# A retention and feed-forward layer: how the first sequence's weights reach and leave the on-chip ring

**Profile.** How to read it: one execution, slowest core, us unless ns; L and a number is a source line. 1 busy time by engine, 2 the same in 40 slices (tenths; PEclk the granted TensorE clock), 3 DMA queues, 4 the chain that set the end, 5 groups by cost and what they waited for, 6 DMA issues and landing times.

```text
span 3038.0 us, 51652 instructions; the slowest of 8 cores (2997.0 to 3038.0 us)
## 1 busy us (share of the span) xinstructions
PE 2883.1 (95%) x16840; PEld 1452.2 (48%) x16840; DVE 1937.6 (64%) x3500; ACT 706.1 (23%) x1175; POOL 972.7 (32%) x1019
## 2 busy tenths in 40 slices
PE   6899898779999999999999999999999999999999
PEld 3565343334456654444446664444445665444444
DVE  5776563157747677767656767775764767665664
ACT  2122231023102233203302223302310223311320
POOL 4442203023303434334311444433331343431320
PEclk9889999889999999999999999999999999999999
DMA  8886977984770024665573014576477002465455
GB/s 265 175 153 123 220 250 208 261 241 160 246 255 29 3 84 174 229 210 194 197 255 122 29 38 143 183 249 209 155 247 240 2 19 93 146 207 195 146 187 191
DMA packets 147841, 511.23 MB, mean 168 GB/s; under 512 B 41728, under 2 KB 48256, under 8 KB 126848
## 3 DMA queue, kind: packets, MB, share of 16 engines
q1 hardware_dynamic: 86624, 417.62, 41.6%
q0 software_dynamic: 50208, 53.61, 8.2%
q10 hardware_dynamic: 10752, 36.70, 3.8%
HBM read 452.19 MB, written 97.52 MB: 181 GB/s over the span
## 4 chain that ended last, share of the span: by engine, by line
PE 81%; DVE 7%; DMA 7%; issue 3%; POOL 1%; DVEq 0%; ACT 0%; SPq 0%; ACTq 0%; POOLq 0%
PE pb L1652 29%; PE pb L1852 22%; PE pb L1547 14%; PE pb L1538 7%; DMA s_n<-sb_sums 5%; PE pb L1742 3%; DMA s_gs<-sb_sums 2%; PE pb L1593 1%; PE pb L1609 1%; DVE sb_sc L1313 1%; DVE sb_ha L1333 1%; PE pb L1556 1%; PE pb L1566 1%; PE pb L1582 1%; DVE sb_st L1006 1%
## 5 line engine op out<-in xcount | busy, mean ns | idle before, releaser
L1652 PE MATMUL pb<-sb_xn,sb_ring 128*128 128x512 bf16 x2688 | 609.0, 379 | 0.0
L1652 PE MATMUL pb<-sb_sums,sb_ring 128*128 128x512 bf16 x2016 | 464.9, 380 | 54.0 <-DVE sb_ha L1333 32.5
L1652 PEld LDWEIGHTS pb<-sb_xn,sb_ring 128*128 128x128 bf16 x2688 | 262.7, 98 | 317.2 <-issue 1.4
L761 POOL TENSOR_TENSOR sb_sc<-sb_sc 128x512 f32<-128x512 f32 x168 | 213.4, 1271 | 441.1 <-DVE sb_sc L1297 440.8
L1652 PEld LDWEIGHTS pb<-sb_sums,sb_ring 128*128 128x128 bf16 x2016 | 191.7, 98 | 305.8 <-issue 87.3
L1852 PE MATMUL pb<-sb_ring,sb_ha 128*128 128x512 bf16 x1344 | 311.8, 379 | 0.2
L705 POOL TENSOR_TENSOR sb_ha<-sb_ha 128x384 bf16<-128x384 f32 x128 | 127.9, 999 | 552.5 <-DVE sb_ha L1095 552.4
L1852 PE MATMUL pb<-sb_ring,sb_sums 128*128 128x512 bf16 x1344 | 293.5, 379 | 0.0
L1095 DVE SCALAR_TENSOR_TENSOR sb_ha<-sb_ha,sb_g,pb 128x128 f32<-128x128 f32 x512 | 176.8, 345 | 173.5 <-PE pb L1566 132.0
L1206 DVE SCALAR_TENSOR_TENSOR sb_xt<-pb,sb_xt 128x512 f32<-128x512 f32 x212 | 139.8, 687 | 188.8 <-PE pb L1852 184.9
L1297 DVE TENSOR_TENSOR sb_sc<-pb,sb_sc 128x512 f32<-128x512 f32 x168 | 116.1, 691 | 212.3 <-PE pb L1652 211.1
(11 more groups left out here) (135 smaller groups left out, 3933.5 us busy)
## 6 DMA issues: line engine op xcount, KB each, us to landing
sb_ring<-s_gs SPq DMA_DIRECT2D x168, 896.0 KB, 6.3
sb_ring<-s_n SPq DMA_DIRECT2D x98, 1024.0 KB, 6.6
sb_xt<-xq SPq DMA_DIRECT2D x76, 512.0 KB, 6.9
sb_xt<-x SPq DMA_DIRECT2D x50, 512.0 KB, 9.9
out<-sb_xt POOLq DMA_DIRECT2D x48, 512.0 KB, 7.1
s_gs<-sb_sums ACTq DMA_DIRECT2D x24, 896.0 KB, 10.0
sb_ring<-s_d SPq DMA_DIRECT2D x16, 1024.0 KB, 15.4
s_gu<-wgu POOLq DMA_DIRECT2D x12, 1024.0 KB, 38.4
```

The source lines that it names most:

```text
L761: e.tensor_tensor(low[unit], mix[unit], snap[unit][j % 2], ALU.subtract).then_inc(p_ev, 1)
L1652: m = e.matmul(pb[b][:], wt[:, o:o + 128], x[:, 512 * kc:512 * (kc + 1)], start=k < 2 and kc == 0, stop=k > 4 and kc == 3, skip_group_chec ...
```

**Starting point.**

| what | value |
|---|---|
| three runs | 3044.59, 3052.37, 3207.67 us (median 3052.37) |
| the profiled execution: its time, its span | 3039.5 us, 3038.0 us (core 5, the slowest) |
| spans of the eight cores | 2997.0 to 3038.0 us |
| PE busy | 2883.1 us (95%) |
| DVE / POOL / ACT busy | 1937.6 (64%) / 972.7 (32%) / 706.1 us (23%) |
| DMA | 511.23 MB, mean 168 GB/s |
| PE busy of 300 to 400 us, granted clock, DMA share | 87.14 us, 0.95, 0.98 |
| PE busy of 500 to 600 us, granted clock, DMA share | 75.38 us, 0.88, 0.85 |
| PE busy of 600 to 700 us, granted clock, DMA share | 77.22 us, 0.88, 0.78 |
| PE busy of 1000 to 1100 us, granted clock, DMA share | 100.00 us, 1.00, 0.09 |

**Computes.**

```python
xn = layernorm(x)                       # x: (32, 2048, 1024) f32, over the last axis
q, k, v = xn @ wq.T, xn @ wk.T, xn @ wv.T      # 16 heads of 64
y = (q @ k^T * D) @ v                   # D[i, j] = gamma_head ** (i - j), causal
y = (y - mean) * rsqrt(var + 1e-5)      # per head group, over time and head width
y = (y * gn_w + gn_b) @ wo.T
wg, wu, wd = (w.astype(f32) / 127 for w in (w_gate, w_up, w_down))   # int32 weights, hidden 3072
f = (silu(xn @ wg.T) * (xn @ wu.T)) @ wd.T
out = x + y + f
```

**Change tried.** It has five parts, of which all but the last act on pair 0 or on what it stores.

1. Gate-up slots 4, 6, 8 and 10 are no longer cast into DRAM and loaded; POOL issues one casting DMA from the int32 weights straight into the ring slot, when that slot is released.
2. The second chunk of pair 0 takes its down slots in the order 4, 5, 6, 7, 0, 1, 2, 3, and uses slots 4 to 7 as the first chunk left them in the ring: 12 loads of down slots in place of 16.
3. Of the seven block forms of a down slot only the five sums are formed and stored, on DVE alone and contiguously by slot (1.25 MB), through three buffers in place of two; the two that were negated copies are read from `s_d`. The signs of the others and of the final adds are turned to match. Pairs 1 to 7 load a down slot as four pieces of 2 KB per partition, where it was one of 8 KB.
4. The columns of the down weights are laid out by block. The waits between pair 0 and pair 1 follow the new buffers.
5. The aside on PE, and its wait, stand behind the sixth product (tile) and only in the steps that have one: w or j in 2, 7, 11 for even pairs, 9 for odd ones.

```diff
+D_ORDER = ((0, 1, 2, 3, 4, 5, 6, 7), (4, 5, 6, 7, 0, 1, 2, 3))
+COMBINED = ((0, 2, 4, 6), (5, 7, 1, 3))
+N_AT = {q: n for n, q in enumerate(COMBINED[0] + COMBINED[1])}
+N_BUF = (0, 1, 0, 1, 2, 0, 1, 2)
+DIRECT = (4, 6, 8, 10)
+ASIDES = ((2, 7, 11), (9,))
...
-                out += [("d", ch, q) for ch in range(2) for q in range(8)]
+                out += [("d", 0, q) for q in range(8)] + [("d", 1, q) for q in range(4)]
...
+        for q in range(4, 8):
+            slot_of[("d", 1, q)], landed[("d", 1, q)] = slot_of[("d", 0, q)], landed[("d", 0, q)]
...
+                    if k in N_COL:
+                        src = dram["s_n"][4 * h:4 * h + 4, :, 1024 * N_COL[k]:1024 * N_COL[k] + 1024]
+                    else:
+                        o = 3072 if k == 0 else 0
+                        src = dram["s_d"][4 * h:4 * h + 4, :, o:o + 1024]
...
+            def direct(w):
+                i = loads.index(("gu", 0, w))
+                wait_released(e, loads[i - R])
+                e.dma_start(out=ring[i % R][:].rearrange("p (a n) -> p a n", a=4),
+                            in_=dram["wgu"][w].rearrange("p (a n) -> p a n", a=4)).then_inc(staged_gu[w], 16)
...
-            def negate(ch, q):
-                n = N_AT[q]
-                e.wait_ge(*landed[("d", ch, q)])
-                wait_n_out(e, n)
-                e.activation(n_out(n, 0), d_block(ch, q, 1, 1), AF.Copy, scale=-1.0).then_inc(na_ev, 1)
-                e.activation(n_out(n, 3), d_block(ch, q, 0, 0), AF.Copy, scale=-1.0).then_inc(na_ev, 1)
...
-                e.tensor_add(n_out(n, 4), b11, b22).then_inc(nv_ev, 1)
-                e.tensor_add(n_out(n, 5), b11, b12).then_inc(nv_ev, 1)
-                e.tensor_add(n_out(n, 6), b21, b22).then_inc(nv_ev, 1)
+                e.tensor_sub(n_out(n, 1), b22, b12).then_inc(nv_ev, 1)
+                e.tensor_sub(n_out(n, 2), b11, b21).then_inc(nv_ev, 1)
+                for k, x, y in ((4, b11, b22), (5, b11, b12), (6, b21, b22)):
+                    e.scalar_tensor_tensor(n_out(n, k), x, -1.0, y, ALU.mult, ALU.subtract).then_inc(nv_ev, 1)
...
-                        for q in (1, 3, 5, 6):
-                            combine(1, q)
+                        combine(1, 5)
+                        combine(1, 7)
+                        e.wait_ge(gs_st[2], 128)
                         x_sums_late(1)
-                        combine(1, 7)
-                        e.wait_ge(n_st[0], 80)
+                        combine(1, 1)
                         x_sums_early(1)
+                        combine(1, 3)
...
-                            elif tile == 1 and w > 0:
+                            elif tile == 5 and w in ASIDES[0]:
                                 e.wait_ge(h_ev, 4 * w)
                                 l_done += aside(P, w)
...
-                            elif i == 1 and j > 0:
+                            elif i == 5 and j in ASIDES[P % 2]:
                                 e.wait_ge(h_ev, h_at(P, j - 1, 3))
                                 l_done += aside(P, j)
```

More of the change, by code:

```diff
@@ L28 @@
 BEFORE = (None, None, 0, 1, 3, 2, 5)
-COMBINED = ((0, 2, 4), (1, 3, 5, 6, 7))
-N_AT = {q: n for n, q in enumerate((0, 2, 4, 1, 3, 5, 6, 7))}
-N_BUF = (0, 0, 0, 1, 0, 1, 0, 1)
+D_ORDER = ((0, 1, 2, 3, 4, 5, 6, 7), (4, 5, 6, 7, 0, 1, 2, 3))
+COMBINED = ((0, 2, 4, 6), (5, 7, 1, 3))
+N_AT = {q: n for n, q in enumerate(COMBINED[0] + COMBINED[1])}
+N_BUF = (0, 1, 0, 1, 2, 0, 1, 2)
+N_ALL = (48, 96, 32)
+N_COL = {1: 0, 2: 1, 4: 2, 5: 3, 6: 4}
+DIRECT = (4, 6, 8, 10)
+STAGED = tuple(w for w in range(12) if w not in DIRECT)
 LAST_ORDER = ((0, 1, 2, 3, 4, 5, 6, 7), (4, 5, 6, 7, 0, 1, 2, 3))
@@ L185, in build_nc @@
     dram["out"] = nc.dram_tensor("out", [BSEQ * NC4, 4, 128, C], F32, kind="ExternalOutput").ap()
-    for nm, n in (("s_a", 6), ("s_gu", NW), ("s_d", 8), ("s_n", 14)):
+    for nm, n in (("s_a", 6), ("s_gu", len(STAGED)), ("s_d", 8)):
         dram[nm] = nc.dram_tensor(nm, [n, 128, 4096], BF16, kind="Internal").ap()
+    dram["s_n"] = nc.dram_tensor("s_n", [8, 128, 5120], BF16, kind="Internal").ap()
     dram["s_gs"] = nc.dram_tensor("s_gs", [2 * NW, 128, 512 * NB], BF16, kind="Internal").ap()
@@ L255, in build_nc @@
         staged_d = [sem(f"staged_d{i}") for i in range(8)]
-        n_st = [sem(f"n_st{i}") for i in range(2)]
+        n_st = [sem(f"n_st{i}") for i in range(3)]
         gs_st = [sem(f"gs_st{i}") for i in range(3)]
@@ L262, in build_nc @@
         done_of = {"g": g_pe, "u": u_pe}
-        v_ev, t_ev, y_ev, g_ev, cast_a, na_ev, a_ev, b_ev, ca_ev = (
-            sem(n) for n in ("v_ev", "t_ev", "y_ev", "g_ev", "cast_a", "na_ev", "a_ev", "b_ev", "ca_ev"))
+        v_ev, t_ev, y_ev, g_ev, cast_a, a_ev, b_ev, ca_ev = (
+            sem(n) for n in ("v_ev", "t_ev", "y_ev", "g_ev", "cast_a", "a_ev", "b_ev", "ca_ev"))
         q_ev, k_ev, s_ev, st_ev, bn_ev, h_ev, d_ev, ln_v, gn_v, z_ev, x_ev, f_ev, m_ev, cv_ev, xcv = (
@@ L278, in build_nc @@
             slot_of[key] = i % R
-            if i >= 3:
+            if key[0] == "gu" and key[2] in DIRECT:
+                landed[key] = (staged_gu[key[2]], 16)
+            elif i >= 3:
                 filled[i % R] += 16
                 landed[key] = (ring_in[i % R], filled[i % R])
+        for q in range(4, 8):
+            slot_of[("d", 1, q)], landed[("d", 1, q)] = slot_of[("d", 0, q)], landed[("d", 0, q)]
         xjobs = [xt_jobs(b) for b in range(4)]
@@ L327, in d_block, with n_parts @@
             slot = ring[slot_of[("d", ch, q)]]
-            return slot[:].rearrange("p (j a c n) -> p j a c n", j=2, a=2, c=2)[:, :, a, c, :]
-        def n_buf(n):
-            return sums[:, 0:7168] if N_BUF[n] == 0 else ht(8, 14)
+            return slot[:, 1024 * (2 * a + c):1024 * (2 * a + c + 1)]
+        def n_parts(n):
+            if N_BUF[n] == 1:
+                return (xn[:, 4096:8192], sums[:, 5120:6144])
+            return (sums[:, 0:5120],) if N_BUF[n] == 0 else (ht(8, 10),)
         def n_out(n, k):
-            return n_buf(n)[:, 1024 * k:1024 * (k + 1)].rearrange("p (j n) -> p j n", j=2)
+            i = N_COL[k]
+            t = n_parts(n)
+            return t[1] if N_BUF[n] == 1 and i == 4 else t[0][:, 1024 * i:1024 * (i + 1)]
         def wait_n_out(e, n):
@@ L340, in wait_n_out @@
             if before > 0:
-                e.wait_ge(n_st[b], 16 * before)
+                e.wait_ge(n_st[b], (32 if b == 1 else 16) * before)
             elif b == 0:
@@ L344, in wait_n_out, with wait_released @@
                 e.wait_ge(gs_st[1], 128)
+            elif b == 1:
+                e.wait_ge(gs_st[1], 128)
+                e.wait_ge(u_pe, 48)
             else:
                 e.wait_ge(d_pe, 15)
+        def wait_released(e, key):
+            kind, a, b = key
+            if kind in ("v", "q", "k"):
+                if kind == "v":
+                    e.wait_ge(v_pe, 2 * (16 * a + 12 + 2 * b + 2))
+                elif kind == "q":
+                    e.wait_ge(q_pe, 32 * a + 24 + 4 * b + 4)
+                else:
+                    e.wait_ge(k_pe, 32 * a + 24 + 4 * b + 4)
+                if a == 0:
+                    e.wait_ge(a_st, 96)
+            elif kind == "gu":
+                e.wait_ge(u_pe, 4 * b + 4)
+                e.wait_ge(cv_ev, 10 * b + 10)
+                e.wait_ge(ca_ev, 4 * b + 4)
+            elif kind == "d":
+                if a == 0 and b < 4:
+                    e.wait_ge(d_pe, b + 1)
+                else:
+                    at_ = D_ORDER[1].index(b)
+                    e.wait_ge(d_pe, 15 + (at_ + 1 if at_ < 7 else 15))
+                if a == 1 or b >= 4 or b in COMBINED[0]:
+                    e.wait_ge(nv_ev, 5 * (N_AT[b] + 1))
+            elif kind == "gs":
+                e.wait_ge(g_pe if b % 2 == 0 else u_pe, g_at(a, b // 2, 7))
+            else:
+                e.wait_ge(d_pe, d_pe0(a) + 5 * (b // 2) + (1 if b % 2 == 0 else 5))
         def w_block(w, t, a, b):
@@ L504, in ring_load @@
                 kind, a, b = key
+                if kind == "gu" and b in DIRECT:
+                    return
                 if i >= R:
-                    wait_released(loads[i - R])
+                    wait_released(e, loads[i - R])
                 dst = ring[i % R][:]
@@ L521, in ring_load @@
                     if a == 1 and b == 0:
-                        e.wait_ge(n_st[0], 80)
-                        e.wait_ge(n_st[1], 48)
-                    src = dram["s_n"][2 * EXEC[b // 2] + b % 2]
+                        for n in range(3):
+                            e.wait_ge(n_st[n], N_ALL[n])
+                    k, h = EXEC[b // 2], b % 2
+                    if k in N_COL:
+                        src = dram["s_n"][4 * h:4 * h + 4, :, 1024 * N_COL[k]:1024 * N_COL[k] + 1024]
+                    else:
+                        o = 3072 if k == 0 else 0
+                        src = dram["s_d"][4 * h:4 * h + 4, :, o:o + 1024]
+                    src = src.rearrange("q p n -> p q n")
```

(55 more changed lines are left out.)

44 lines of the change are left out of this document (9 added, 35 removed).

**Effect.** The kernel now needs 4.5% less time.

Against the kernel before on the same chips, the time fell to 0.9548 of what it was, 95% interval 0.9526 to 0.957. The profiled execution took 2912.18 us, where that of before took 3039.5 us. Executions in which the cores of one die ran at a lower granted clock are left out of this comparison, on both sides.

The account below looks back on a forecast made before the run. PE was taken to bound the kernel except in pair 0 and at waits in pairs 1 to 7. Pair 0's 47 us and the waits' 36 make 83; 3052 less 83 is about 2970 us, between 2935 and 3015.

Parts of the forecast that it names:

- both places: Pair 0, with about 47 us to come back, and the waits in pairs 1 to 7, with 36 us.
- the wait in the feed-forward steps: Pairs 1 to 7: PE waits for the previous step's last product, 77 times, 43.9 us; 36 us expected back.
- the gate-up stage: Pair 0: PE waits 8.6 us where stores compete with casts; about 4 us expected back, as direct casts still read int32.
- The waits for down slots: Pair 0: PE waits 24.5 us for down slots; about 20 us expected back.
- 6 for the clock: Pair 0's stretch: PE's granted clock, 0.88 on average, should give back some 6 us more.
- the chain that it named: Pair 0: down-sum stores, 45.05 and 30.49 us each on full DMA engines, delay ring slot release and pair 1's starting sums.
- The gap before pair 1: Before pair 1: PE waits 21.5 us; about 17 us expected back, since the last adds remain.
- The strongest case against: Pairs 1 to 7: 98 four-piece down loads each cost PE 1.5 us, 147 us; end near 3116 us; slower given 0.03.
- the three sums per down slot in a slower form: Down slots: DVE pays three slower forms per slot, ACT less; neither sets the end there.

**Why the prediction was wrong.**

It named both places and the direction: 83 us less, 2970 us in a range of 2935 to 3015. The kernel came out below that range, at 2912 us: the time fell to 0.9548 of before, and the two profiled executions differ by 127 us. Two terms of the sum were sized far too small: the wait in the feed-forward steps, given 36 us where 58.9 came back, and the gate-up stage of the first pair of chunks (pair 0), given 4 us where 19.5 came back.

The main cause of the gain is in two halves. In pairs 1 to 7 it is the needless wait on PE for the last product of the step before, 59 us; moving it and keeping it only in the steps that use it, with nothing else changed, in the kernel before, took the feed-forward stages of these pairs from 1085.3 to 1027.7 us and the kernel to 0.98 of its time. In pair 0 it is 66 us, of transfers that held PE back: writing the sums of the down weights contiguously in the kernel before, with nothing else changed, gave back 34 of the 47 us of the down stage and the gap behind it, and putting the four casts that go straight into the ring back through DRAM, in the kernel after, cost 16.5 of the 19.5 us of the gate-up stage. The change removes the loss of the down stage twice over: with its stores scattered in 2 KB pieces again, but smaller, in three buffers and with no wait behind them, it lost only 9 us.

Step by step:

- The wait in the feed-forward steps of pairs 1 to 7 was summed from its idle rows, 77 waits, 43.9 us, and 36 of them were counted because DVE was expected to fall behind PE. This step failed in its size, twice. Nothing had to be taken off: with the change PE waits for DVE nowhere in these products, and of the 1026.4 us 84 steps of 12.08 us make 1014.7; the rest is other work of PE between them. And something had to be added: each wait also costs the 0.16 us by which a matmul's shown duration, 379 ns, exceeds the rhythm of 216 ns in flow, 12.6 us for 77 waits. 43.9 and 12.6 make 56.5; 58.9 us were measured. The rest is the clock behind the gap: in the kernel before pair 1 started at the lower level, with 9 matmuls of 512 columns 430 ns apart where the rhythm is 216, some 2 us; with the change there are none. So with the wait alone taken out and the gap still there, 57.6 us came back.
- The gate-up stage was given 4 of 8.6 us, since the direct casts still read int32. This step failed in its size too; that the casts compete with the stores was right. 19.5 us came back on average, 20.0 on the profiled core. Two things were missed. The wait rows held only part of the loss. This is PE of the kernel before in that stage (us, PE busy, other engines, granted clock, DMA share, GB/s):

```profile
293.00:471.00 178.00, 159.70 (x718) 70.68 (x716) 99.56 (x228) 50.82 (x91) 20.99 (x21) 0.97 0.85 231
```

It is 14 us short besides the 4.1 us wait that both kernels have at the stage's end, and the granted clock of 0.97 is some 5 us more (counted by starts, 18 matmuls came 430 ns behind the one before in place of 216, some 4 us; with the change none did). And a direct cast takes less of the DMA engines than one through DRAM: 6.5 us of all 16 for each MB, in packets of 5.5 KB, against 9.8 us (24.5% of 188 us, over 4.70 MB) in packets of some 550 bytes. With the casts through DRAM put back, the stores beside them landed in 11.2 us in place of 7.5 and the stage lost 16.5 us; the four loads that come back with them are part of that.
- The waits for down slots were given 20 of 24.5 us, and 6 for the clock. On the profiled cores the stage went from 141.3 to 112.0 us, 29.3. This step was nearly right as a sum, and the chain that it named was there. Its list of reasons lacked one: it named the four loads that are dropped, the smaller stores, the third buffer and the wait that goes, and left out that the stores become contiguous. What it named would have done by itself: with the stores still scattered and all the rest of the change in place, some 42 of the 47 us of the down stage and the gap come back, against 4 us lost in pair 1. But with contiguous stores none of it is needed for much. Undone one by one, the shared slots cost 0.3 us and the larger stores 0.6 in the stage and 3.9 in pair 1; both volumes together 7 and 1; two buffers with the wait 0.2. So that the sum came near is in part luck. The long landing times of the stores, 30 and 45 us, were put down to full DMA engines; contiguous stores of the same size land in 13.8 us at the median where the scattered ones took 27.2. The clock's share came out as forecast: some 4 us in the stage, where 23 matmuls came 430 ns behind the one before and with the change 7, and the 2 us behind the gap.
- The gap before pair 1 was given 17 of 21.5 us, because the last adds would remain. All of it came back, and the adds do not show: the four adds that pair 1 needs first run under the matmuls of the other four banks, and PE starts pair 1 without a gap. In the kernel before they stood on DVE behind the wait for the stores.
- The strongest case against, that loads in four 2 KB pieces make PE wait in pairs 1 to 7, did not come. These loads land in 7.7 us where they took 6.6, and a down stage takes 96.7 us in both kernels. With four slots of ring ahead, PE never waits for them.
- That the three sums per down slot in a slower form would cost nothing was right. On DVE each takes 1.25 us, where the plain sum took 0.68, and DVE's busy time rises from 1937.6 to 1954.0 us; no wait of PE for them appears.

On the two profiled cores the sum was short by 22 us in the feed-forward steps, 16 in the gate-up stage, 5 in the gap and 3 in the down stage, less 1 us by which pair 0 began later: the 44 us between 83 and 127.

What stays open is how the other 13 of the 47 us divide between the bytes, the number of buffers, the wait and the order of the sums while the stores are scattered: these were undone only beside contiguous stores, where both volumes together cost 7 us and the buffer with the wait nothing. In the kernel before with contiguous stores alone, the chain that was left ran for 31 us through a store of the output (from 518.4 us) and for 19 us through the last store of the sums; no run tests the first. How the 16.5 us of the direct casts divide between the casts' form and the four loads that they save stays open too.

**What to carry to other kernels.**

A wait that repeats in every step costs more than its idle row, by the part of a matmul that no longer runs under the next; multiply it by the number of steps, and look for waits that stand in steps with nothing to wait for. Where a stage is held by transfers, look at the bytes per packet and at the landing time before the volume: the same 1.75 MB landed in 27.2 us in pieces of 2 KB and in 13.8 us in one piece per partition, and the scattering cost nothing on the side that had slack, here the later loads. Fewer bytes and more buffers can do the same; when each of two cures suffices, undoing either one alone in the changed kernel shows next to nothing, and the test is to apply one alone to the kernel before. Sum a stage's loss from the busy time and the granted clock of its stretch, not from the wait rows alone.

**What the hardware showed unasked.**

The start of pair 0's gate-up stage jumps by some 20 us between executions and cores, with no change of the kernel. The reason lies in one stretch, 100 to 260 us, in the first retention stage. First core 5 of the kernel before, then core 5 of the kernel after with its third store buffer taken away, whose first 260 us hold the same work as those of after (PE busy and count, PEld, DVE, ACT, POOL, granted clock, DMA share, GB/s):

```profile
100.00:260.00 160.00, 160.00 (x1209) 96.37 (x1207) 111.18 (x235) 33.77 (x60) 63.22 (x85) 0.81 0.83 157
```

```profile
100.00:260.00 160.00, 154.98 (x1380) 98.33 (x1378) 124.47 (x263) 38.20 (x68) 68.62 (x92) 1.00 0.97 158
```

At a granted clock of 0.81 PE does 1209 matmuls in the stretch; at 1.00 it does 1380 and is even idle for 5 us. The 0.81 is no mean of the levels of 1.2 and 2.4 GHz: on core 5 of before each of its sixteen 10 us shows 0.81 or 0.82, and its matmuls of 512 columns start 260 ns apart, where on core 6 they start 216 ns apart. In the trace of before cores 4 and 5 have the late start (278 us) and a granted clock of 0.81 from 100 to 260 us, the other six the early start (257 to 262 us) and 0.99 or 1.00; in that of after all eight have the late start. In two further executions of after cores 2, 3, 6 and 7, and then cores 0, 1, 6 and 7, had a mean clock of 0.988 and ended some 20 us behind the others, which had 0.998. In both executions shown, PE did little from 80 to 100 us (12.35 and 12.34 of 20 us busy). What decides which of the two an execution takes, no run here shows. It moves a kernel's time by 0.7%, which is more than several of the experiments differ by, so stages were compared and not ends.
